# Mixing scores contracted over 128 + 64 channels instead of 96 + 96

### Which function is being tuned?

```python
xn = _layernorm(x, ln_w)                                   # (32, 128, 192)
Q = xn[:, None, :, :] * W_qk[None, :, None, :]              # 12 heads
attn = jnp.einsum('bhse,bhte->bhst', Q, Q) / math.sqrt(eb)  # contraction over 192 channels
attn = jnp.where(causal[None, None], attn, -jnp.inf)
attn = jax.nn.softmax(attn, axis=-1)
Vv = xn[:, None, :, :] - avg_wte[None, None, None, :]
out = jnp.einsum('bhst,bhte->bhse', attn, Vv)
```

### What was edited?

The 192 channels are split as 128 + 64 instead of 96 + 96. The block of 64 is transposed twice, into partitions 0 to 63 and 64 to 127 of `xt`, from a copy that `xn` now holds behind its high and low parts (one further instruction each on ScalarE and VectorE). VectorE scales the 128-channel block for 12 heads; GpSimd scales the 64-channel block for 8 head columns over all 128 partitions: heads 0 to 3 and 8 to 11 in the lower half, 4 to 7 and again 8 to 11 in the upper (the last are not used). TensorE now does, for the three banks, mask and 128-channel product, and then the three 64-channel products: bank 0 from the lower row half, bank 1 from the upper, bank 2 from the lower. The weights are loaded by five transfers instead of one. The diff, without the changed allocation of `wqk` and the changed scaling of the weights:

```diff
@@ -96,10 +96,11 @@
         ytmp = sb("ytmp", [L, D])
         ypre = sb("ypre", [L, D])
         hc = sb("hc", [L, 2, D])
-        xn = [sb(f"xn{q}", [L, 2 * D], F32R) for q in range(2)]
+        xn = [sb(f"xn{q}", [L, 2 * D + 2 * L], F32R) for q in range(2)]
         xs = [sb(f"xs{q}", [L, 3, L], F32R) for q in range(2)]
-        xt = [sb(f"xt{q}", [DC, 2, L]) for q in range(2)]
-        ys = sb("ys", [DC, 2, H, L])
+        xt = [sb(f"xt{q}", [L, 2, L]) for q in range(2)]
+        ys = sb("ys", [L, H, L])
+        ys_half = sb("ys_half", [L, 2 * HG, L])
         nmax = sb("nmax", [L, 2, H])
         rsum = sb("rsum", [L, 2, H])
         rinv = sb("rinv", [L, 2, H])
...
@@ -188,7 +189,13 @@
         WO_ROWS = ([(0, 128, 0)], [(128, 192, 0), (0, 64, 64)], [(64, 192, 0)])
         raw = [g[0][:, :], g[1][:, :], probs[:].rearrange("p a h l -> p (a h l)")[:, 0:GW]]
         POOL_IMAGES = 16
-
+        HALF_HEADS = ((0, (0, 2 * HG)), (64, (HG, 2 * HG)))
+        FIRST_LOADS = 11
+
+
+        def twice(x, part):
+
+            return x[:, 2 * D + L * part:2 * D + L * part + L].rearrange("p (a d) -> p a d", a=2)
 
         def conv_done(k):
 
...
@@ -218,7 +225,11 @@
             sp.dma_start(ln_g[:], io["ln_g"].to_broadcast([L, D])).then_inc(first_in, 16)
             sp.dma_start(ln_b[:], io["ln_b"].to_broadcast([L, D])).then_inc(first_in, 16)
             sp.dma_start(ln_w[:], io["ln_w"].to_broadcast([L, D])).then_inc(first_in, 16)
-            sp.dma_start(wqk[:], io["w_qk"].rearrange("(c p) h -> p c h", c=2)).then_inc(first_in, 16)
+            sp.dma_start(wqk[:, 0, :], io["w_qk"][0:L]).then_inc(first_in, 16)
+            for at, heads in HALF_HEADS:
+                for i, lo in enumerate(heads):
+                    sp.dma_start(wqk[at:at + 64, 1, HG * i:HG * i + HG],
+                                 io["w_qk"][L:D, lo:lo + HG]).then_inc(first_in, 16)
             sp.dma_start(nreg[:], io["nreg"]).then_inc(first_in, 16)
             sp.dma_start(mask[:], io["mask"]).then_inc(first_in, 16)
             for c in range(2):
...
@@ -250,8 +261,9 @@
 
             def scale_1(k, q):
                 pool.wait_ge(xt_ready, k + 1)
-                nc.gpsimd.tensor_tensor(ys[:, 1], xt[q][:, 1, None, :].to_broadcast([DC, H, L]),
-                                        wqk[:, 1, :, None].to_broadcast([DC, H, L]), ALU.mult).then_inc(ys1_ready, 1)
+                nc.gpsimd.tensor_tensor(ys_half[:], xt[q][:, 1, None, :].to_broadcast([L, 2 * HG, L]),
+                                        wqk[:, 1, 0:2 * HG, None].to_broadcast([L, 2 * HG, L]),
+                                        ALU.mult).then_inc(ys1_ready, 1)
 
             def normalise(k, q):
                 pool.wait_ge(rinv_ready, k + 1)
...
@@ -337,9 +349,12 @@
                                                ALU.mult).then_inc(hc_ready, 1)
 
             def low_part(k, q):
-                dve.wait_ge(xn_hi, k + 1)
+                dve.wait_ge(xn_hi, 2 * k + 2)
                 nc.vector.scalar_tensor_tensor(xn[q][:, D:2 * D], hc[:, q], rstd2[:, q:q + 1], f32(xn[q][:, 0:D]),
                                                ALU.mult, ALU.subtract).then_inc(xn_lo, 1)
+                nc.vector.scalar_tensor_tensor(twice(xn[q], 1), hc[:, q, None, L:D].to_broadcast([L, 2, 64]),
+                                               rstd2[:, q:q + 1], f32(twice(xn[q], 0)), ALU.mult,
+                                               ALU.subtract).then_inc(xn_lo, 1)
 
             def take_xs(k, q):
                 dve.wait_ge(xs_in_bank, k + 1)
...
@@ -347,8 +362,8 @@
 
             def scale_0(k, q):
                 dve.wait_ge(xt_ready, k + 1)
-                nc.vector.tensor_tensor(ys[:, 0], xt[q][:, 0, None, :].to_broadcast([DC, H, L]),
-                                        wqk[:, 0, :, None].to_broadcast([DC, H, L]), ALU.mult).then_inc(ys0_ready, 1)
+                nc.vector.tensor_tensor(ys[:], xt[q][:, 0, None, :].to_broadcast([L, H, L]),
+                                        wqk[:, 0, :, None].to_broadcast([L, H, L]), ALU.mult).then_inc(ys0_ready, 1)
 
             def row_max(k, q, j):
 
...
@@ -480,10 +496,12 @@
             def high_part(k, q):
                 act.wait_ge(hc_ready, k + 1)
                 nc.scalar.activation(xn[q][:, 0:D], hc[:, q], ACT.Identity, scale=rstd2[:, q:q + 1]).then_inc(xn_hi, 1)
+                nc.scalar.activation(twice(xn[q], 0), hc[:, q, None, L:D].to_broadcast([L, 2, 64]), ACT.Identity,
+                                     scale=rstd2[:, q:q + 1]).then_inc(xn_hi, 1)
 
             def take_xt(k, q):
                 act.wait_ge(xt_in_bank, k + 1)
-                nc.scalar.activation(xt[q][:].rearrange("p c l -> p (c l)"), o_ps[0:DC, 0:2 * L],
+                nc.scalar.activation(xt[q][:].rearrange("p c l -> p (c l)"), o_ps[:, 0:2 * L],
                                      ACT.Copy).then_inc(xt_ready, 1)
 
             def take_probs_t(k):
...
@@ -569,7 +587,7 @@
                     pe.wait_ge(bank_free[i], n)
 
             def transpose_xn(k, q, used, back2):
-                pe.wait_ge(xn_lo, k + 1)
+                pe.wait_ge(xn_lo, 2 * k + 2)
                 wait_bank(0, used)
                 for i in range(3):
                     ins = nc.tensor.transpose(ring[0][:, L * i:L * i + L].bitcast(F32R), xn[q][:, L * i:L * i + L],
...
@@ -578,10 +596,11 @@
                 if back2:
                     pe.wait_ge(h_added, k - 2)
                 for c in range(2):
-                    nc.tensor.matmul(o_ps[0:DC, L * c:L * c + L], xn[q][:, DC * c:DC * c + DC], identr[:],
-                                     start=(c == 0), stop=False, skip_group_check=True)
-                    ins = nc.tensor.matmul(o_ps[0:DC, L * c:L * c + L], xn[q][:, D + DC * c:D + DC * c + DC],
-                                           identr[:], start=False, stop=(c == 1), skip_group_check=True)
+                    for part in range(2):
+                        at = (D, L)[c] * part + (0, 2 * D)[c]
+                        ins = nc.tensor.matmul(o_ps[:, L * c:L * c + L], xn[q][:, at:at + L], identr[:],
+                                               start=(c == 0 and part == 0), stop=(c == 1 and part == 1),
+                                               skip_group_check=True)
                 ins.then_inc(xt_in_bank, 1)
 
             def scores(k, q):
...
@@ -594,11 +613,12 @@
                         pe.wait_ge(exp_ready, 3 * k - 2 + j)
                     nc.tensor.matmul(s_ps[:, j, :], identr[:], maskr[:, None, :].to_broadcast([L, HG, L]),
                                      start=True, stop=False)
-                    for c in range(2):
-                        ins = nc.tensor.matmul(s_ps[:, j, :], xt[q][:, c, :],
-                                               ys[:, c, HG * j:HG * j + HG, :].rearrange("p h l -> p (h l)"),
-                                               start=False, stop=(c == 1))
-                    ins.then_inc(s_ready, 1)
+                    nc.tensor.matmul(s_ps[:, j, :], xt[q][:, 0, :],
+                                     ys[:, HG * j:HG * j + HG, :].rearrange("p h l -> p (h l)"), start=False, stop=False)
+                for j, (at, lo) in enumerate(((0, 0), (64, 0), (0, HG))):
+                    nc.tensor.matmul(s_ps[:, j, :], xt[q][at:at + 64, 1, :],
+                                     ys_half[at:at + 64, lo:lo + HG, :].rearrange("p h l -> p (h l)"), start=False,
+                                     stop=True).then_inc(s_ready, 1)
 
             def transpose_probs(k, q, used):
                 pe.wait_ge(probs_ready, k + 1)
```

More of the change, by code:

```diff
@@ L85, in mixing_phase @@
         ln_w = sb("ln_w", [L, D])
-        wqk = sb("wqk", [DC, 2, H])
+        wqk = sb("wqk", [L, 2, H])
         nreg = sb("nreg", [L, 1])
@@ L400, in _ @@
             convolve(0, 0, TAP_STEPS)
-            dve.wait_ge(first_in, 16 * 7)
+            dve.wait_ge(first_in, 16 * FIRST_LOADS)
             nc.vector.tensor_copy(identr[:], ident[:]).then_inc(identr_ready, 1)
             nc.vector.tensor_copy(maskr[:], mask[:]).then_inc(maskr_ready, 1)
-            nc.vector.tensor_tensor(wqk[:], wqk[:], wqk[:], ALU.mult).then_inc(wqk_sq, 1)
+            w_used = wqk[:].rearrange("p c h -> p (c h)")[:, 0:H + 2 * HG]
+            nc.vector.tensor_tensor(w_used, w_used, w_used, ALU.mult).then_inc(wqk_sq, 1)
             dve.wait_ge(wqk_sq, 1)
-            nc.vector.tensor_scalar(wqk[:], wqk[:], float(D) ** -0.5, None, ALU.mult).then_inc(wqk_sq, 1)
+            nc.vector.tensor_scalar(w_used, w_used, float(D) ** -0.5, None, ALU.mult).then_inc(wqk_sq, 1)
             nc.vector.tensor_scalar(nneg[:], nreg[:], -1.0, None, ALU.mult).then_inc(nneg_ready, 1)
```

### What does the profiler show before the change?

How to read it: one execution, slowest core, us unless ns; L and a number is a source line. 1 busy time by engine, 2 the same in 40 slices (tenths; PEclk the granted TensorE clock), 3 DMA queues, 4 the chain that set the end, 5 groups by cost and what they waited for, 6 DMA issues and landing times. The chain is left out here.

```text
span 1193.9 us, 21904 instructions
## 1 busy us (share of the span) xinstructions
PE 1111.1 (93%) x7640; PEld 939.6 (79%) x7640; DVE 900.9 (75%) x1680; ACT 675.1 (57%) x2368; POOL 472.5 (40%) x332
## 2 busy tenths in 40 slices
PE   2799999999999999999958999979999999969998
PEld 1477787787787777778648999878888888859998
DVE  6877878878878788776888995156788887648884
ACT  1465465455455455546525665145788888846664
POOL 2645655655555554354343221003444444411110
PEclk9899999999999999999988997796999999979999
DMA  8854355355345441000008000001000000000001
GB/s 208 210 103 91 72 103 99 69 99 105 70 90 107 79 81 27 1 1 1 1 4 210 10 0 0 1 5 61 1 0 0 0 0 0 1 1 21 26 26 33
DMA packets 26180, 60.21 MB, mean 50 GB/s; under 512 B 4307, under 2 KB 17350, under 8 KB 25734
## 3 DMA queue, kind: packets, MB, share of 16 engines
q0 software_dynamic: 7056, 38.54, 16.9%
q1 hardware_dynamic: 19062, 20.86, 6.9%
HBM read 55.94 MB, written 3.15 MB: 49 GB/s over the span
## 5 line engine op out<-in xcount | busy, mean ns | idle before, releaser
L498 ACT ACTIVATE probs<-s_ps,nmax 128x128 f32<-128x128 f32 x384 | 134.4, 372 | 141.1 <-DVE nmax L356 141.1
L598 PE MATMUL s_ps<-ys,xt 96*128 96x512 f32 x384 | 183.3, 599 | 0.0
L619 PE MATMUL ring<-w,xs 128*128 128x512 f32 (+1 forms) x640 | 164.9, 380 | 1.5 <-ACT probs_t L492 1.5
L1477 ACT ACTIVATE probs_a<-s_ps_a,nmax_a 128x128 f32<-128x128 f32 x384 | 136.0, 392 | 50.5 <-DVE nmax_a L1406 50.4
L1358 POOL TENSOR_TENSOR probs_a<-probs_a,rinv_a 128x768 f32<-128x768 f32 x64 | 94.0, 1469 | 127.1 <-DVE rinv_a L1418 127.1
L619 PEld LDWEIGHTS ring<-w,xs 128*128 128x128 f32 x640 | 115.7, 192 | 25.3 <-ACT probs_t L492 1.7
L245 POOL TENSOR_TENSOR rstd<-mv,nhalf 128x1 f32<-128x1 f32 x32 | 61.1, 1909 | 184.7 <-DVE mv L314 184.7
L1097 ACT ACTIVATE gf_f<-hid_ps_f,b 128x256 f32<-128x256 f32 x192 | 79.4, 464 | 92.8 <-PE hid_ps_f L1176 89.7
L625 PE MATMUL o_ps<-g,probs_t 128*128 128x192 f32 x768 | 130.2, 326 | 1.0 <-ACT probs_t L492 1.0
L598 PEld LDWEIGHTS s_ps<-ys,xt 96*128 96x128 f32 x384 | 73.9, 192 | 67.1 <-issue 63.0
L1174 PE MATMUL hid_ps_f<-xs_f,w 128*128 128x256 f32 x768 | 121.1, 290 | 5.4 <-DVE xs_f L942 5.4
(11 more groups left out here) (187 smaller groups left out, 2435.8 us busy)
## 6 DMA issues: line engine op xcount, KB each, us to landing
wte_acc<-in_wte POOLq DMA_DIRECT2D x49, 768.0 KB, 9.7
cls_a<-in_a SPq DMA_DIRECT2D x10, 576.0 KB, 12.0
out<-h SPq DMA_DIRECT2D x16, 192.0 KB, 2.0
x_pad<-in_x SPq DMA_DIRECT2D x2, 1152.0 KB, 26.4
raw<-in_ffn_w SPq DMA_DIRECT2D x4, 384.0 KB, 7.0
g<-in_w_o SPq DMA_DIRECT2D x1, 1152.0 KB, 9.4
g<-in_w_o SPq DMA_DIRECT2D x2, 576.0 KB, 12.9
probs<-in_w_o SPq DMA_DIRECT2D x1, 1152.0 KB, 18.4
```

What stands on the lines that cost most here:

```text
L498: ins = nc.scalar.activation(probs[:, q, i, :], s_ps[:, j, L * (i % HG):L * (i % HG) + L], ACT.Exp, bias=nmax[:, q, i:i + 1], accum_out=rs ...
L598: ins = nc.tensor.matmul(s_ps[:, j, :], xt[q][:, c, :], ys[:, c, HG * j:HG * j + HG, :].rearrange("p h l -> p (h l)"), start=False, stop=( ...
L619: nc.tensor.matmul(ring[b][:, 0:hi - lo], stack[i], w5[:, i, lo:hi], start=(i == 0), stop=False)
L1477: ins = nc.scalar.activation(probs[:, q, GR * p + g, :], s_ps[:, p, L * g:L * g + L], ACT.Exp, bias=nmax[:, q, p, g:g + 1], accum_out=rsum ...
```

### How fast was the old version?

| what | before |
|---|---|
| median of 3 runs (range) | 1191.52 us (1190.88 to 1193.19) |
| profiled execution, time and span | 1195.88 us, span 1193.9 us |
| TensorE matmul busy | 1111.1 us, 93% of the span |
| VectorE / ScalarE / GpSimd busy | 900.9 / 675.1 / 472.5 us |
| mean granted TensorE clock | 0.961 of full |
| GpSimd scaling of `ys` (L253, 96x1536) | 32 times, mean 2842 ns |
| VectorE scaling of `ys` (L350, 96x1536) | mean 1744 ns between 60 and 440 us |
| low part of `xn` (L341, 128x192) | 32 times, mean 2771 ns |

### Did it help?

The kernel now needs 2.9% more time.

| | before | after |
|---|---|---|
| median (range) | 1191.2 us (1190.72 to 1193.19, 4 runs) | 1226.31 us (1221.91 to 1231.66, 4 runs) |
| profiled span, granted clock | 1193.9 us, 0.961 | 1226.4 us, 0.960 |
| TensorE matmul busy | 1111.1 us | 1102.9 us |
| one image: its first score product to the next image's | 17.65 us | 18.70 us |

The kernel is slower: the ratio is 1.0293, 95% interval 1.0248 to 1.0339. The last transposes of the mixing stage begin at 608.5 us instead of 575.7, 32.8 us later, while the first score product begins at 26.6 instead of 26.8. So the loss lies in the mixing stage, spread over its images: 31 x 1.05 = 32.6 us.

A forecast was written before the change was run, and what follows sets the result against it. TensorE bounds the kernel before; after the change a loop through bank 0, VectorE and ScalarE does: 4.2 + 4.1 + 9.7 = 18.0 us, 0.35 more an image. Over 31 images 11 us, plus perhaps 1 for loads: 1,203 us, range 1,193 to 1,214.

The forecast's parts named there:

- TensorE bounds the mixing stage, and two halves side by side save it 0.86 us an image: Mixing stage: TensorE waits for nothing, 17.65 us an image; if two 64-channel products overlap, it loses one product, 0.86 us.
- A second loop through ScalarE is almost as long, with 0.1 to 0.2 us of slack: Mixing stage: ScalarE frees ring bank 0 at 258.48, TensorE starts the next transposes at 258.71, 0.1 to 0.2 us of slack.
- The first bank is complete 4.2 us after the scores begin: Score products after the change: three masks, three 128-channel products and one 64-channel product, 4.13, with the tail about 4.2 us.
- 9.7 us from the transposes of one image to its scores: Last piece of the loop: from transposes at 258.71 to score products at 268.40, 9.7 us, taken as unchanged.
- The sum: Loop per image in the mixing stage: 4.2 + 4.1 + 9.7 = 18.0 us, 0.35 more than before the change.
- Whether or not the halves overlap: 64-channel score products: the loop becomes 18.0 us an image whether or not products in different row halves overlap.
- The extra high and low parts lie under slack: Extra high and low parts for the copied 64 channels: claimed to lie under slack; no size given.
- The extra small loads add perhaps 1 us: Start of the kernel: four more small loads add perhaps 1 us.
- VectorE will be ready sooner: Before the first row maximum: GpSimd's scaling shrinks from 1,536 to 1,024 columns, so VectorE is ready sooner and the bank decides.
- The other side of the forecast: Mixing stage: the second loop has more slack, TensorE stays the bound and keeps 0.86 us an image, 1,165 us; faster 0.16.

### Why the prediction had the cause and missed the size

The cause of the loss is the order of the score products, not the channels that they contract. The change finishes PSUM bank 0 behind the masks and first products of all three banks. The first row maximum then starts 4.66 us after the scores began instead of 3.72; the exponentials of two banks, the copy that frees the ring bank and the transposes of the next image follow it at a fixed distance. The changed kernel with the 64-channel products done first, the masks last and nothing else changed took 1193.76 us, ratio 1.0003 (0.9987 to 1.0020) to the kernel before. The kernel before with only the order changed took 1213.54 us, ratio 1.0175. That is the whole loss given back in one run and some 60% of it made in the other. By the traces the order makes 0.76 of the 1.05 us an image; almost all of the rest is the half rows (0.18) and the wider transposes (0.10).

**"TensorE bounds the mixing stage, and two halves side by side save it 0.86 us an image": wrong on both counts, by little on the first.** Rows of the kernel before: first one of the image that the forecast was read from, where the scores begin at 250.75, then those of an image further on.

```profile
256.73 1.47 PE L608 MATMUL ring<-ident,probs 128*128 128x128 f32 x12
...
258.37 0.49 PE L564 MATMUL y_ps<-pw,conv 96*128 96x192 f32 x2
```

```profile
515.42 0.53 PE L595 MATMUL s_ps<-maskr,identr 128*128 128x512 f32 x1
...
518.46 0.68 DVE L356 TENSOR_REDUCE nmax<-s_ps 128x4 f32<-128x512 f32 x1
...
522.04 1.57 ACT L492 ACTIVATE probs_t<-ring 128x512 f32<-128x512 f32 x3
...
523.23 0.51 PE L575 MATMUL ring<-identr,xn 128*128 128x128 f32 x3
...
533.01 0.53 PE L595 MATMUL s_ps<-maskr,identr 128*128 128x512 f32 x1
```

At 515 us the first row maximum comes 3.04 us after the scores began instead of 3.72. ScalarE's first copy then ends 0.67 us before the transposes instead of 0.23, and the image takes 17.59 us instead of 17.65. An image at 74 us, its first row maximum at 2.29 us, took 17.60 us; one at 233 us, its first row maximum at 3.89 us, took 17.82. So 17.59 us is about what TensorE itself needs, and in most images of the kernel before the loop through the other engines was already the longer of the two, by 0.06 us. The profile puts down no wait of TensorE there: the row ahead of the transposes, 258.37 plus 0.49 us, ends behind their start at 258.71. The saving was too large as well: from the scores to the transposes of the probabilities TensorE took 256.73 - 250.75 = 5.98 us before and 5.41 after the change, 0.57 less and not 0.86. With all 64-channel products in the lower half it took 6.27, so going to half rows and back costs 0.29 us; the wider transposes take 0.10 more.

**"A second loop through ScalarE is almost as long, with 0.1 to 0.2 us of slack": the loop was right, the slack was wrong.** The forecast took the stretch from the first row maximum to the next transposes as 4.1 us, the observed 4.24 less a slack of 0.15. It is 4.26 us in the changed kernel and 4.25 in the kernel before with only the order changed, and in both TensorE waits for it. So there was no slack to take off. It came from comparing the end of ScalarE's copy with the start of the transposes, and that distance is the hand-over itself: 0.24 us in the changed kernel, where TensorE waits, and 0.23 before. Worth 0.15 us an image.

**"The first bank is complete 4.2 us after the scores begin": the term that missed most, measured at 4.66 us.** The forecast counted 3.27 us for three masks and first products, 0.86 for the product behind them and 0.07 for the tail. In the kernel before with only the order changed, the second products begin at 3.42 us, and VectorE begins 0.20 us after their two passes of 0.43 us: 4.48, so the term was 0.28 short. The half rows add 0.18: with full rows in their place and everything else as after the change, the first row maximum came at 4.47 and the kernel took 1220.22 us instead of 1226.31. The Trainium skill, TensorEngine Tiling (Array Packing), Key Properties, says that changing the tiling mode drains TensorE; the trace agrees, since the weight load, which ran 0.43 us ahead of its matmul with full rows, starts together with it at the change to half rows, after 0.76 us without a load instead of 0.24.

**"9.7 us from the transposes of one image to its scores": 9.78.** The wider transposes to 128 partitions take 0.10 us longer.

**The sum.** 18.0 was forecast, and 0.28 + 0.18 + 0.15 + 0.08 of missed terms make 18.7, the measured 18.70. Over 31 images the missing 0.70 us is 22 us, the distance from 1203 to 1226 us within 1 us. Each term was read a few hundredths to tenths too short, and a loop that is passed 31 times multiplied all of them.

**"Whether or not the halves overlap": right.** With all 64-channel products in the lower half, so that none run side by side, the kernel took 1226.39 us, the same, and TensorE's wait per image fell from 1.33 to 0.46 us. The overlap by itself saves 0.87 us an image and is lost in the wait, as foretold. The same page of the Trainium skill says in that section that different tiles can run matmuls in parallel, which this number bears out.

**"The extra high and low parts lie under slack": right.** The extra high part is 0.39 us on ScalarE and the extra low part 0.34 us on VectorE. They are in the kernel with the 64-channel products first too, which loses nothing.

**"The extra small loads add perhaps 1 us": wrong and small.** The first score product starts at 26.6 us instead of 26.8.

**"VectorE will be ready sooner": right.** GpSimd's scaling fell from 2.75 to 1.89 us in the image shown, and with it VectorE's `ypre`, which ends 0.2 us behind it in both kernels, from 2.45 to 1.60 us. VectorE then idled 1.55 us at the bank. The other side of the forecast, TensorE alone as the bound and 1,165 us, did not come: no kernel was measurably faster than the one before.

### What carries over to other kernels?

When a bank is handed to another engine as soon as it is full, the time from the first product of the group to the first full bank matters more than the total of the group: put the products that are done as a group (here those side by side) first, and the ones that complete a bank last, bank by bank. Here that took back the whole loss, though it won nothing. Before crediting work taken off a busy engine, walk the loop through the other engines and back to it; where two loops take 17.59 and 17.65 us, a saving in the shorter one is worth nothing. And take each piece of such a loop from the start of one row to the start of the next, hand-overs included, not from durations added up.

### What did the runs show of the hardware that was not expected?

- Going between full and half rows costs a look-ahead of weights. At the entry to the 64-row products and at the return to the transposes of the probabilities, the weight loads stand idle for 0.76 us instead of 0.24. The two changes together cost TensorE 0.29 us an image (6.27 us with all products in one half, 5.98 before). The first row maximum starts 0.19 us later than with full rows (4.66 against 4.47 us).
- Two products of 64 rows in different halves, for different banks, overlap fully. The six passes of three products (each float32 product shows as two) take 1.98 us, against 2.84 us with all in one half. That is 0.86 us, two passes of 0.43.
- VectorE's `ypre`, an operation on two tensors in SBUF, starts behind a GpSimd scaling and ends 0.2 us after it, however long that takes. An operation of the same kind and size (`hc`) takes 0.42 us while GpSimd is idle. Timeline before, then after:

```profile
249.75 0.42 DVE L336 SCALAR_TENSOR_TENSOR hc<-h,mv,ln_w 128x192 f32<-128x192 f32 x1 [0.66 <-POOL rstd L249]
...
262.53 2.75 POOL L253 TENSOR_TENSOR ys<-xt,wqk 96x1536 f32<-96x1536 f32 x1
...
263.04 2.45 DVE L321 SCALAR_TENSOR_TENSOR ypre<-ytmp,rstd,ln_b 128x192 f32<-128x192 f32 x1
```

```profile
256.79 1.89 POOL L264 TENSOR_TENSOR ys_half<-xt,wqk 128x1024 f32<-128x1024 f32 x1
...
257.31 1.60 DVE L333 SCALAR_TENSOR_TENSOR ypre<-ytmp,rstd,ln_b 128x192 f32<-128x192 f32 x1
```

265.28 and 265.49 are the two ends before, 258.68 and 258.91 after. The Trainium skill, SBUF — State Buffer, section "SBUF: two separate sides", says that the interfaces which the two engines share are an exclusive lock for a whole instruction. The rows agree.
